# A four-layer gated kernel: the second batch's feature tiles of the one-bit feed-forward placed between the first batch's token tiles, with written-out engine orders

**Profiler page.** The page is one execution under the profiler, slowest core; times in us unless marked ns, Lnnn a source line. Parts: engine busy times, 40 slices in busy tenths (PEclk is TensorE's granted clock), DMA queues, the critical chain, the costliest instruction groups (busy, mean ns, idle before and its releaser), DMA issues. The chain is left out here.

```text
span 1116.8 us, 16294 instructions
## 1 busy us (share of the span) xinstructions
PE 983.4 (88%) x5468; PEld 762.7 (68%) x5469; DVE 639.9 (57%) x1312; ACT 407.8 (37%) x654; POOL 275.5 (25%) x260
## 2 busy tenths in 40 slices
PE   5899999969999999857857799889995899999995
PEld 3677878858888887545746678767883466666663
DVE  5676849941222213668877899756776433333331
ACT  2544522211111112587565678254551121211210
POOL 3000000132454533350041211200000244444442
PEclk8999999979999999778989899979996899999998
DMA  4600040015666653002000010054116132222231
GB/s 138 196 13 20 19 134 20 29 48 148 190 188 197 177 133 95 0 1 76 1 0 2 1 38 2 3 184 147 39 39 207 33 47 45 42 45 47 47 42 19
DMA packets 67810, 79.61 MB, mean 71 GB/s; under 512 B 12656, under 2 KB 52171, under 8 KB 67755
## 3 DMA queue, kind: packets, MB, share of 16 engines
q1 hardware_dynamic: 54123, 60.27, 16.5%
q0 software_dynamic: 13632, 18.62, 9.7%
HBM read 60.73 MB, written 17.83 MB: 70 GB/s over the span
## 5 line engine op out<-in xcount | busy, mean ns | idle before, releaser
L2773 PE MATMUL ps<-w_L_ffn_w,room 128*128 x312 | 148.5, 599 | 0.6 <-DVE room L2934 0.6
L269 POOL TENSOR_TENSOR norm_vec<-norm_vec,powers 128x4 f32<-128x4 f32 (+3 forms) x27 | 28.8, 1068 | 378.8 <-DVE norm_vec L263 377.9
L2570 DVE TENSOR_TENSOR room<-room,ps 128x1024 f32<-128x1024 f32 x24 | 29.3, 1220 | 112.1 <-PE ps L2362 58.9
L2737 POOL DMA_INDIRECT out_x<-f_yo,f_give x39 | 62.0, 1589 | 122.6 <-DVE f_yo L2951 119.7
L2839 ACT ACTIVATE room<-ps 128x512 f32<-128x512 f32 x39 | 23.3, 597 | 181.0 <-PE ps L2773 181.0
L2773 PEld LDWEIGHTS ps<-w_L_ffn_w,room 128*128 128x128 f32 x312 | 56.8, 192 | 41.8 <-issue 39.8
L2371 PE MATMUL ps<-b_room,room 128*128 128x256 f32 x384 | 85.0, 379 | 0.0
L2371 PEld LDWEIGHTS ps<-b_room,room 128*128 128x128 f32 x384 | 72.9, 190 | 9.9
L2337 POOL DMA_INDIRECT acc_rows<-f_eo,f_idx x32 | 52.4, 1637 | 101.6 <-DVE f_eo L2599 51.2
L430 PE MATMUL ps<-a_vblk,a_pT 128*128 128x51 f32 (+1 forms) x640 | 77.2, 277 | 0.0
L430 PEld LDWEIGHTS ps<-a_vblk,a_pT 128*128 128x128 f32 (+1 forms) x640 | 76.6, 197 | 0.3 <-issue 0.2
(11 more groups left out here) (380 smaller groups left out, 2074.8 us busy)
## 6 DMA issues: line engine op xcount, KB each, us to landing
w_L_ffn_w<-in_L_ffn_w SPq DMA_DIRECT2D x24, 512.0 KB, 9.0
b_room<-in_L_ffn_Wg SPq DMA_DIRECT2D x16, 512.0 KB, 4.7
b_room<-in_L_ffn_Wu SPq DMA_DIRECT2D x16, 512.0 KB, 6.5
b_room<-in_L_ffn_Wd SPq DMA_DIRECT2D x16, 512.0 KB, 6.6
xn_rows<-xn_sb SPq DMA_DIRECT2D x8, 512.0 KB, 2.9
x_sb<-in_x SPq DMA_DIRECT2D x4, 512.0 KB, 7.0
xn_sb<-in_L_ffn_w SPq DMA_DIRECT2D x2, 1024.0 KB, 8.1
x_sb<-acc_rows SPq DMA_DIRECT2D x4, 512.0 KB, 5.4
```

The source lines that it names most:

```text
L2570: dve.tensor_tensor(hT[p][:, :, :].rearrange("p a c -> p (a c)"), ge[p][:, :], ps[:, 2:4, :].rearrange("p a c -> p (a c)"), ALU.mult).then ...
L2737: pool.indirect_dma_start(out_rows[:, :], bass.IndirectOffsetOnAxis(ap=give[:, j:j + 1], axis=0), yo[j % 2][:, :], None, compute_op=ALU.ad ...
L2773: m = pe.matmul(ps[:, banks[p], :], xsT[p][:, i * P:(i + 1) * P], w[:, e, i, :], start=(i == 0), stop=(i == KT - 1))
```

**Starting point.**

| what | value |
|---|---|
| time, median of 3 runs | 1113.58 us (1112.82 to 1113.81) |
| time of the profiled execution | 1118.79 us |
| its span | 1116.8 us |
| granted TensorE clock, mean | 0.938 of full speed |
| TensorE (PE) busy | 983.4 us, 88% |
| VectorE (DVE) busy | 639.9 us, 57% |
| ScalarE (ACT) busy | 407.8 us, 37% |
| GpSimd (POOL) busy | 275.5 us, 25% |

**Task.**

```python
def _L1_xattn_ref(q, k, v, Wq, bq, Wk, bk, Wv, bv):
    qp = jnp.einsum('bsd,ed->bse', q, Wq) + bq
    kp = jnp.einsum('bsd,ed->bse', k, Wk) + bk
    vp = jnp.einsum('bsd,ed->bse', v, Wv) + bv
    z = jnp.einsum('bqe,bke->bqk', qp, kp)
    z = jax.nn.sigmoid(z / scale)
    return jnp.einsum('bqk,bkd->bqd', z, vp)

def _L1_ffn_ref(x, w1, conv_w, conv_b, w2):
    # act_quant: round each row to 8 bits by its own largest value; weight_quant: weights to -1, 0, 1
    h = bit_linear(x, w1)                         # 256 -> 1024 features
    h = depthwise_conv1d(h.transpose(0, 2, 1), conv_w, conv_b)   # 3 taps along the tokens
    h = jax.nn.silu(h.transpose(0, 2, 1))
    return bit_linear(h, w2)                      # 1024 -> 256, rows of h rounded again

x = x + jnp.tanh(g_xattn[1]) * _L1_xattn_ref(_layernorm(x), ctx_1024, ctx_1024, ...)
x = x + jnp.tanh(g_ffn[1]) * _L1_ffn_ref(_layernorm(x), ...)
```

**Change tried.** In the attention, `values` is called for one pair of token tiles at a time, some of them before the last row turns and scores; the waits of each call are given at the call. The one-bit stage's first four row turns get a bank each (4 to 7). The high and low parts of the rows are kept for each batch by itself, and the outputs of feature tiles 12 to 15 get a buffer, `late`, in the room of the first batch's parts. From tile 10 on feature tiles use bank pair 2 alone, the first batch's `turn` uses pair 1 alone, and `turn_back` pair 0. Feature tiles 10 to 15 stand between the token tiles of the first batch, in the lists of all three engines. The loops that made the lists (`tensor`, `scalar`, `vector`) are removed, and every call is written out; the arithmetic is unchanged. The diff, cut:

```diff
-    def turn_rows(self, pe, u):
+    def turn_rows(self, pe, u, *free):
+
         K = self.K
         pe.wait_ge(self.norm.by_act, 2 * u + 2)
-        if u >= 2:
-            pe.wait_ge(self.turned, u - 1)
+        for sem, n in free:
+            pe.wait_ge(sem, n)
         for t in (2 * u, 2 * u + 1):
...
-    def values(self, pe, g):
-
-        b = g * 512 // S
+    def values(self, pe, n, *free):
+
+        g, u = n // 2, n % 2
         pe.wait_ge(self.s_z, g + 1)
-        for u in range(2):
-            n = 2 * g + u
-            if n >= 2:
-                pe.wait_ge(self.s_x, n - 1)
-            for j in range(2):
-                m = pe.matmul(self.K.ps[:, 2 + n % 2, j * D:(j + 1) * D],
-                              self.zT[g % 2][:, (2 * u + j) * P:(2 * u + j + 1) * P], self.v[:, b, :], start=True, stop=True)
-            m.then_inc(self.s_y, 1)
+        for sem, count in free:
+            pe.wait_ge(sem, count)
+        for j in range(2):
+            m = pe.matmul(self.K.ps[:, 2 + n % 2, j * D:(j + 1) * D],
+                          self.zT[g % 2][:, (2 * u + j) * P:(2 * u + j + 1) * P], self.v[:, g * 512 // S, :], start=True, stop=True)
+        m.then_inc(self.s_y, 1)
...
+    PAIR = (0, 1, 2, 0, 1, 2, 0, 1, 2, 0, 2, 2, 2, 2, 2, 2)
+    TURN = ((1, 1, 1, 1, 1, 1, 1, 1), (1, 2, 1, 2, 1, 2, 1, 2))
...
-        self.xh = sbuf(nc, ctx, tag + "xh", [P, KT, B * S], F32R)
-        self.xl = sbuf(nc, ctx, tag + "xl", [P, KT, B * S], F32R)
+        self.xh, self.xl = [None, None], [None, None]
+        for b in (1, 0):
+            with ExitStack() as passing:
+                where = ctx if b else passing
+                self.xh[b] = sbuf(nc, where, tag + f"xh{b}", [P, KT, S], F32R)
+                self.xl[b] = sbuf(nc, where, tag + f"xl{b}", [P, KT, S], F32R)
+        self.late = sbuf(nc, ctx, tag + "late", [P, 4, S])
...
     def hidden(self, b, f):
 
+
         if b == 1 and f < 4:
             return self.K.xnT[:, f // 2, (f % 2) * S:(f % 2 + 1) * S]
+        if b == 1:
+            return self.late[:, f - 4, :]
         return self.act_s[:, f, :]
...
     def bank(self, u):
-        return (4 if u < 4 else 6) + u % 2
-
-    def turn_rows(self, pe, u, free):
-        pe.wait_ge(*free)
+        return 4 + u if u < 4 else 6 + u % 2
+
+    def turn_rows(self, pe, u, *free):
+        for sem, n in free:
+            pe.wait_ge(sem, n)
         pe.wait_ge(self.s_deq, 2 * u + 2)
...
+    def turn(self, pe, b, i, *free):
         if i == 0:
             pe.wait_ge(self.a_sb, 8 * b + 8)
-        elif i == 1:
-            pe.wait_ge(self.y_sb, 9 if b == 0 else 16)
-        else:
-            pe.wait_ge(self.qf_sb, b * TB + i - 1)
+        for sem, n in free:
+            pe.wait_ge(sem, n)
         for f in range(self.FT):
-            m = pe.transpose(self.K.ps[:, 2 + 2 * (i % 2) + f // 4, (f % 4) * P:(f % 4 + 1) * P],
+            m = pe.transpose(self.K.ps[:, 2 * self.TURN[b][i] + f // 4, (f % 4) * P:(f % 4 + 1) * P],
                              self.hidden(b, f)[:, i * P:(i + 1) * P], self.K.ident[:, :])
...
-    def turn_back(self, pe, b, i):
+    def turn_back(self, pe, b, i, *free):
         pe.wait_ge(self.qf_sb, b * TB + i + 1)
-        if i:
-            pe.wait_ge(self.u_sb, b * TB + i)
-        else:
-            pe.wait_ge(self.y_sb, 10 if b == 0 else 16)
+        for sem, n in free:
+            pe.wait_ge(sem, n)
         for f in range(self.FT):
...
-    def down(self, pe, b, i):
+    def down(self, pe, b, i, *free):
         n = b * TB + i
         pe.wait_ge(self.u_sb, n + 1)
-        if n >= 2:
-            pe.wait_ge(self.x_done, n - 1)
-        if n == TB + 1:
-            pe.wait_ge(self.tw.s_set, 4)
+        for sem, count in free:
+            pe.wait_ge(sem, count)
         for f in range(self.FT):
...
-    def tensor(self, pe, sig):
-        FT = self.FT
-        for u in range(4):
-            self.turn_rows(pe, u, (sig.s_y, 8) if u < 2 else (self.xl_sb, u - 1))
-        self.up(pe, 0, (sig.s_z, 4))
-        self.up(pe, 1, (sig.s_x, 8))
-        self.up(pe, 2, (self.xl_sb, 4))
...
-        for b in range(B):
-            if b:
-                for n in range(FT + 4, 2 * FT):
-                    self.up(pe, n, (self.u_sb, TB) if n == FT + 4 else (self.y_sb, n - 2))
-                    if n == FT + 4:
-                        pe.wait_ge(self.x_done, TB)
-                        self.tw.total(pe, 7)
-            self.turn(pe, b, 0)
-            self.turn(pe, b, 1)
-            self.turn_back(pe, b, 0)
-            for i in range(TB):
-                if i + 2 < TB:
-                    self.turn(pe, b, i + 2)
-                if i + 1 < TB:
-                    self.turn_back(pe, b, i + 1)
-                if b == 0 and i >= TB - 2:
-                    self.up(pe, FT + 2 + i - (TB - 2), (self.qf_sb, i + 1))
-                self.down(pe, b, i)
-                if b and i == TB - 3:
-                    self.side.first_turns(pe)
-        self.side.first_scores(pe)
...
-                nxt.turn_rows(pe, 2)
-                nxt.turn_rows(pe, 3)
+                nxt.turn_rows(pe, 2, (nxt.turned, 1))
+                nxt.turn_rows(pe, 3, (nxt.turned, 2))
+                nxt.turn_rows(pe, 4, (nxt.turned, 3))
+                nxt.values(pe, 0)
+                nxt.values(pe, 1)
                 nxt.scores(pe, 1)
-                nxt.values(pe, 0)
-                nxt.turn_rows(pe, 4)
-                nxt.turn_rows(pe, 5)
-                nxt.scores(pe, 2)
-                nxt.values(pe, 1)
-                nxt.turn_rows(pe, 6)
-                nxt.turn_rows(pe, 7)
-                nxt.scores(pe, 3)
-                nxt.values(pe, 2)
-                nxt.values(pe, 3)
-                bit.tensor(pe, nxt)
+                nxt.turn_rows(pe, 5, (nxt.turned, 4))
+                nxt.scores(pe, 2, (nxt.s_z, 1))
+                nxt.values(pe, 2, (nxt.s_x, 1))
+                nxt.values(pe, 3, (nxt.s_x, 2))
+                nxt.values(pe, 4, (nxt.s_x, 3))
+                nxt.values(pe, 5, (nxt.s_x, 4))
...
+                bit.up(pe, 9, (bit.y_sb, 7))
+                bit.turn(pe, 0, 0, (bit.y_sb, 8))
+                bit.up(pe, 10, (bit.y_sb, 9))
+                bit.turn_back(pe, 0, 0, (bit.y_sb, 10))
+                bit.turn(pe, 0, 1, (bit.qf_sb, 1))
+                bit.up(pe, 11, (bit.y_sb, 11))
+                bit.down(pe, 0, 0, (bit.xl_sb, 7))
+                bit.turn(pe, 0, 2, (bit.qf_sb, 2))
+                bit.turn_back(pe, 0, 1, (bit.u_sb, 1))
+                bit.up(pe, 12, (bit.y_sb, 12))
+                bit.down(pe, 0, 1, (bit.xl_sb, 8))
+                bit.turn(pe, 0, 3, (bit.qf_sb, 3))
+                bit.turn_back(pe, 0, 2, (bit.u_sb, 2))
...
+                bit.up(pe, 14, (bit.y_sb, 14))
+                bit.down(pe, 0, 3, (bit.x_done, 2))
+                bit.turn(pe, 0, 5, (bit.qf_sb, 5))
+                bit.turn_back(pe, 0, 4, (bit.u_sb, 4))
+                bit.up(pe, 15, (bit.y_sb, 15))
+                bit.turn(pe, 0, 6, (bit.qf_sb, 6))
+                bit.turn_back(pe, 0, 5, (bit.u_sb, 5))
+                bit.down(pe, 0, 4, (bit.x_done, 3))
+                bit.turn(pe, 0, 7, (bit.qf_sb, 7))
+                bit.turn_back(pe, 0, 6, (bit.u_sb, 6))
+                bit.down(pe, 0, 5, (bit.x_done, 4))
+                bit.down(pe, 0, 6, (bit.x_done, 5))
+                bit.turn_back(pe, 0, 7, (bit.u_sb, 7))
+                bit.turn(pe, 1, 0, (bit.qf_sb, 8))
+                bit.down(pe, 0, 7, (bit.x_done, 6))
+                bit.turn(pe, 1, 1, (bit.y_sb, 16))
+                bit.turn_back(pe, 1, 0, (bit.u_sb, 8))
+                bit.turn(pe, 1, 2, (bit.qf_sb, 9))
...
                 rows(4)
+                bit.rows(act, 0)
                 nxt.sigmoid(act, 2)
-                bit.rows(act, 0)
                 nxt.copy_rows(act, 6)
+                bit.quantise(act, 0)
                 nxt.copy_rows(act, 7)
+                bit.rows(act, 1)
                 nxt.sigmoid(act, 3)
-                bit.quantise(act, 0)
-                bit.rows(act, 1)
+                bit.quantise(act, 1)
+                bit.rows(act, 2)
...
+                bit.centre(act, 10)
+                bit.scaled(act, 0, 0)
+                bit.copy_back(act, 0, 0)
+                bit.silu(act, 9)
+                bit.centre(act, 11)
+                bit.scaled(act, 0, 1)
+                bit.silu(act, 10)
+                bit.copy_back(act, 0, 1)
+                bit.scaled(act, 0, 2)
+                bit.centre(act, 12)
...
-                    bit.moments(dve, g)
-                    if g:
-                        bit.largest(dve, g - 1)
+                bit.norm.shift(dve, 0)
+                nxt.residual(dve, 2, bit.stat)
+                nxt.residual(dve, 3, bit.stat)
+                bit.largest(dve, 0)
+                bit.moments(dve, 1)
+                nxt.residual(dve, 4, bit.stat)
+                bit.norm.shift(dve, 1)
+                nxt.residual(dve, 5, bit.stat)
```

(300 more changed lines are left out.)

26 lines of the change are left out of this document (11 added, 15 removed).

**After the run.** The edit saved 1.3% of the run time.

The changed kernel takes 1100.47 us (median of 4 runs, 1099.47 to 1102.23) against 1113.69 us for the kernel before on the same chip (1112.82 to 1117.75): ratio 0.9867, 95% interval 0.9845 to 0.989, or 13.2 us less. The profiled execution has a span of 1100.4 us at a mean granted clock of 0.949.

A forecast was written before the change was run, and what follows sets the result against it. No single engine was taken to bound the attention and one-bit stage; VectorE came nearest, the rest being lists waiting for each other. Savings of 9, 5 and 1 us, less 1 us, gave 1099.5 us, range 1093 to 1107 us.

The forecast's parts named there:

- The mixed stretch: First to second batch's first token turn: shrinks from 54.5 us towards VectorE's 43.9 us, to 45.5 us, 9 us saved.
- the chain that the prediction had called short enough: Feature tiles from 11 on, sharing one bank pair: five tiles in series take 29 us, below VectorE's time.
- The second batch's token tiles: Token tiles of the second batch: they start with less filling, which gives 1 us more.
- The part ahead of the token tiles: Ahead of the feature tiles: the path through rounding and GpSimd's multiplication ends about 5 us earlier, two waits being undone.
- Behind the stage: After the stage: nothing depends on a fixed transfer; 1 us is left for clock and waits later on.
- The feared other side: Crossed orders run token and feature tiles in series, 60.5 for 54.5 us; with 3 us lost in front, 1122 us.

**Why the kernel became 13 us faster, and where the prediction erred.**

**The main cause: feature tiles and token tiles now run beside each other.** The kernel went from 1113.69 to 1100.47 us. With everything else of the change kept but the old order put back from the first token turn on, it lost about 12.6 us of that again (1113.54 us, beside 1115.53 us for the kernel before on the same chip, whose median with the changed kernel was 1113.69 us). So what lies ahead of the token turns gave 2.2 us by itself; with the order ahead of the token turns put back alone and the overlap kept, the kernel stayed 10.8 us (0.97%) below the one before, and the two add up to 13.0 of the 13.2 us. In the traces the stretch between the two batches' first token turns went from 54.50 to 46.20 us, and to 54.44 us with the old order put back; the second batch's token tiles went from 31.16 to 28.47 us, and to 32.19 us.

What the overlap removed is VectorE's idle time where one block of work ends and the next begins. VectorE is the busiest engine of the two stretches together; before, it was idle for 18.5 of 85.7 us, and five of its waits make up 13.7 us of that. L2036 is the scale of a token tile, waiting for its turn on TensorE, and L2063 a residual, waiting for its down product:

```profile
531.36 1.23 DVE L2036 TENSOR_REDUCE f_tv<-ps 128x1 f32<-128x1024 f32 x1 [3.33 <-PE ps L2005]
...
551.93 0.48 DVE L2063 SCALAR_TENSOR_TENSOR x_sb<-ps,f_tv,x_sb 128x256 f32<-128x256 f32 x1 [3.17 <-PE ps L2028]
...
574.02 1.23 DVE L2036 TENSOR_REDUCE f_tv<-ps 128x1 f32<-128x1024 f32 x1 [3.15 <-PE ps L2005]
...
578.93 1.23 DVE L2036 TENSOR_REDUCE f_tv<-ps 128x1 f32<-128x1024 f32 x1 [1.56 <-PE ps L2005]
...
601.99 0.48 DVE L2063 SCALAR_TENSOR_TENSOR x_sb<-ps,f_tv,x_sb 128x256 f32<-128x256 f32 x1 [2.45 <-PE ps L2028]
```

The first stands in the first batch's first token tiles, the second at their end, the third and fourth in the second batch's first token tiles, the last at their end. Between these edges VectorE was nearly full: it was busy for 15.2 of 16.1 us from 531.4 to 547.5 us, in the token tiles, and for 12.6 of 12.8 us from 558.1 to 570.9 us, in the feature tiles. In the new order it is idle for 8.3 of 74.7 us. The clock explains little of this: in the old order the mixed stretch took 54.50 us at a granted clock of 0.90 and 54.44 us at 0.93. For the second batch's token tiles it was 31.16 us at 0.95 and 32.19 us at 0.86, so that by an estimate from these two about 0.6 of the 2.7 us gained there may be the clock, which is 1.00 in the new order.

**The mixed stretch: predicted 45.5 us, measured 46.2 us, though not for the reason given.** The prediction took VectorE's busy time before, 43.9 us, as the floor and added 1 to 2 us. But VectorE was busy for only 39.14 us of the new stretch: 4.8 us of its work (residuals, weight sums, the next layer's first moments) was moved behind the second batch's first token turn. Of the other 7 us, 5.6 were waits in the chain that the prediction had called short enough: the matmuls, centre and taps of one feature tile after the other on the single bank pair, estimated at 5.8 us a tile. Here are the first taps of tiles 11 to 14 after, from VectorE's timeline, with the idle time before them:

```profile
523.55 1.28 DVE L1998 SCALAR_TENSOR_TENSOR f_va<-ps,f_cws,f_va 128x1023 f32<-128x1023 f32 x1 [2.74 <-ACT f_va L1991]
...
530.04 1.28 DVE L1998 SCALAR_TENSOR_TENSOR f_va<-ps,f_cws,f_va 128x1023 f32<-128x1023 f32 x1 [2.26 <-ACT f_va L1991]
...
536.54 1.28 DVE L1998 SCALAR_TENSOR_TENSOR f_va<-ps,f_cws,f_va 128x1023 f32<-128x1023 f32 x1 [0.22 <-ACT f_va L1991]
...
542.58 1.28 DVE L1998 SCALAR_TENSOR_TENSOR f_va<-ps,f_cws,f_va 128x1023 f32<-128x1023 f32 x1 [0.37 <-ACT f_va L1991]
```

They stand 6.3 us apart on average (19.03 us for three), and each ends a wait of VectorE for ScalarE's centre, 5.6 us in all. The size of a link was thus nearly right (6.0 to 6.5 us where 5.8 us were estimated). What the prediction left out is what VectorE has to do meanwhile: ahead of tiles 11 and 12 its list holds one token tile's scale (1.7 us), and it waits for 2.74 and 2.26 us; from tile 13 on residuals and weight sums stand there too, and the waits are 0.22 and 0.37 us. About 1 us of the longest wait is the clock: tile 11's eight matmuls start 0.43 us apart until 521.4 us, at a granted clock of 0.50, and 0.23 to 0.25 us apart behind that. Chain and VectorE share the limit here: with the sums over the next layer's weights made twice, VectorE was busy for 2.28 us more in this stretch, and it took 1.39 us more. Whether another order of VectorE's list would save the two long waits was not run.

**The second batch's token tiles: predicted 1 us, measured 2.7 us.** This term was under-sized. The prediction put 1 us on a start with less filling. Before, VectorE was busy for 23.29 of 31.16 us, and its waits for the first token turns alone were 5.4 us, for the last down products 2.4 us. After, VectorE has more to do, 27.22 of 28.47 us, and waits for nothing: the work moved here from the mixed stretch and the earlier token turns fill those gaps. With the weight sums made twice, this stretch took 2.16 us more, with VectorE busy for 2.15 us more. Taken together, the two stretches had 67.2 us of VectorE work in 85.7 us before, and have 66.4 us in 74.7 us after. As work moves between them, only the sum over both is a floor for what was measured.

**The part ahead of the token tiles: predicted 5 us, measured 1.5 us in the two traces.** This step missed. The prediction named two waits as undone by the new order: one of VectorE for the attention's values, 4.79 us, and one of TensorE for a low part that frees a turn bank, 7.59 us. The second did go: TensorE's waits for low parts were 11.2 us in this part before and are 5.9 us, of which 3.12 us stand just ahead of feature tile 0. The first did not: VectorE waits for values for 6.4 us in all, in three waits, and for 3.6 and 2.5 us in two more traces with the new front.

Feature tile 0 comes 40.73 us behind the attention's first row turn in place of 43.46 us, and after 37.6 and 38.2 us in two more traces with the new front, against 42.2 and 42.3 us in two more with the old one. Then 0.7 us of this gain, on average, is given back (33.50, 32.12 and 33.35 us for feature tiles 0 to 9, against 32.26, 32.25 and 32.26 us). TensorE reaches feature tile 0 after a wait, at the lower of its two clock levels, and now stays there for longer. Its timeline after, 1.2 GHz at first:

```profile
477.73 0.77 PE L1982 MATMUL ps<-f_xh,f_q 128*128 128x512 f32 x1 [3.12 <-DVE f_xl L1963]
478.29 0.63 PE L1982 MATMUL ps<-f_xl,f_q 128*128 128x512 f32 x1
...
483.41 0.62 PE L1982 MATMUL ps<-f_xl,f_q 128*128 128x512 f32 x1
...
484.10 0.39 PE L1982 MATMUL ps<-f_xl,f_q 128*128 128x512 f32 x1
```

A matmul of the same shape takes 0.63 us until 483.8 us and 0.39 us from then on, at 2.4 GHz. So tiles 0 and 1 took 6.6 us, where the kernel before had three tiles done in 6.4 us. The granted clock over feature tiles 0 to 9 was 0.81 against 0.93. It was 0.99 from 470.2 to 477.1 us, and TensorE was in its wait of 3.12 us when it fell. That is consistent with the Trainium skill, "TensorE: Matmul & The Clock Gate", section "HAM oscillation — how this bites in real kernels", which says that TensorE falls to its lower clock when it waits long enough between bursts of matmuls, so that the burst behind begins slowly.

The clock also goes with the length of the whole part, in either order:

| order ahead of the token tiles | length, us | granted clock |
|---|---|---|
| new, the changed kernel | 74.23 | 0.84 |
| new, changed kernel with the weight sums made twice | 71.50 | 0.88 |
| new, old order from the first token turn on | 69.73 | 0.93 |
| old, the kernel before | 75.72 | 0.82 |
| old, with the new order behind | 74.49 | 0.84 |
| old, kernel before with the weight sums made twice | 74.52 | 0.84 |

At the same clock of 0.84 the two orders are only 0.3 us apart. The new order's advantage shows in the two traces in which the clock stayed up for longer; that the new order is the reason why it did is likely from its shorter waits of TensorE, but three traces with each do not show it. By their means the new order is worth 3.1 us (71.8 us against 74.9 us), not 5. The timed runs put it between 2.2 us, with the old order from the token turns on, and 4.0 us, with the overlap kept and intervals that overlap. The size of this part is thus known to a few microseconds only, and how much of it is the clock stays open.

**Behind the stage: predicted 1 us lost, 0.87 us longer in the two traces.** That agreement means little, as the same code took between 511.1 and 515.1 us in six traces.

**The sum.** Predicted 9 + 5 + 1 - 1 = 14 us; the timed runs gave 13.2. The front was over-sized and the second batch's token tiles under-sized by nearly the same amount (1.9 us by the mean of the traces, and 1.7 us). That the total came within 1 us is in part luck. The feared other side, token and feature work in series at 60.5 us (29 and 31.4 us, which make 60.4), did not occur: TensorE was idle for 10.5 of 46.2 us in the mixed stretch, yet no wait of VectorE there was longer than 2.74 us.

**What to carry to other kernels.**

Where two blocks of work of the same stage leave the busiest engine idle at their starts and ends, while they fill and drain, put one between the other. The most that this can gain is that engine's idle time over all the blocks that exchange work, 18.5 of 85.7 us here; 11.0 us of it were gained. It needs places of their own for both kinds, here one bank pair each and a buffer for outputs that used to wait for the first batch's. And it needs other work in that engine's list between any two links of a chain: where there was too little, VectorE still waited for 2.74 and 2.26 us. The Trainium skill, "Perfetto Trace Analysis", section "Optimization Strategy", says that a kernel whose most-contended engine changes over time may gain by interleaving those regimes. Here that condition was not needed: the two blocks put together, the first batch's token tiles and the second's feature tiles, had the same busiest engine, VectorE, with 25.42 of 31.41 us and 18.49 of 23.09 us, and the gain came from its idle time at their edges. Once mixed, small side work on that engine counts: with eight sums made twice, 4.43 us more of VectorE's time lengthened the two stretches by 3.55 us, where in separate blocks 4.46 us more lengthened the first by 1.30 us and the timed kernel not measurably.

**What the runs showed of the hardware.**

The earlier start of feature tile 0 met the clock at its lower level for about 6 us (0.63 us a matmul in place of 0.39 us); over three traces with each order 0.7 of 3.8 us of the gain up to there was given back behind it. Unchanged code ahead of the stage moved its start between 437.0 and 441.8 us over six traces, which is a third of the whole gain: two spans alone would have credited the change with 16.4 us. This goes with the granted clock of TensorE in the 20 us from 240 us on: 0.96 in the three traces that start at 437.0 to 437.2 us, then 0.90 (438.9 us), 0.85 (440.4 us) and 0.81 (441.8 us).
